# Four quads fetched by single rows instead of three, and taken first in their block

### Which function is being tuned?

```python
emb = emb_tables[f_idx, x_sparse]
lin = lin_tables[f_idx, x_sparse]
linear_logit = lin.sum(axis=1)
s = emb.sum(axis=1)
fm_logit = 0.5 * ((s * s).sum(axis=-1) - (emb * emb).sum(axis=(1, 2)))
h = jnp.concatenate([emb.reshape(emb.shape[0], F * D), x_dense], axis=1)
h = jax.nn.relu(h @ W0 + b0)      # 845 -> 1024
h = jax.nn.relu(h @ W1 + b1)      # 1024 -> 512
h = jax.nn.relu(h @ W2 + b2)      # 512 -> 256
dnn_logit = (h @ Wout + bout)[:, 0]
return jax.nn.sigmoid(linear_logit + fm_logit + dnn_logit)
```

### What was edited?

Four quads are fetched by single rows, (4, 5), (4, 9), (4, 13) and (4, 15): 304 rows by the sync engine, 208 by ScalarE, in batches of 16, the first two of them in block 0 ahead of the square of the sum. Quads fetched by rows come directly behind the tail slice in their block, on VectorE and on TensorE, and there ahead of the second layer of the block before. VectorE also finishes a block's small sums (`finish_part`) and copies the third layer's bias one block later than before.

```diff
--- before.py
+++ after.py
@@ -16,15 +16,27 @@
 QUADS = 6
 SLICES = QUADS + 1
 TAIL_SLICE = QUADS
-ORDER = [TAIL_SLICE] + list(range(QUADS))
 BLOCKS = 16
 RING = 4
 QUARTERS = P // BLOCK
-BY_ROW = ((4, 7), (4, 11), (4, 15))
+BY_ROW = ((4, 5), (4, 9), (4, 13), (4, 15))
 LOADED = 32
 BATCHES = len(BY_ROW) * P // LOADED
-SP_ROWS = [(unit * P + a, n) for unit in range(3) for a, n in ((0, 32), (32, 32), (64, 32))]
-ACT_ROWS = {2 * n + 1: (n // 2 * P + 96 + n % 2 * 16, 16) for n in range(6)}
+SP_ROWS = [(unit * P + a, n) for unit in range(4) for a, n in ((0, 32), (32, 32), (64, 16)) if unit < 3 or a < 64]
+ACT_ROWS = {0: [(80, 16), (96, 16)], 1: [(112, 16)]}
+ACT_ROWS |= {2 + n: [(P + n // 3 * P + 80 + n % 3 * 16, 16)] for n in range(6)}
+ACT_ROWS |= {8 + n: [(3 * P + 64 + n * 16, 16)] for n in range(4)}
+
+
+def slice_order(b):
+
+    early = [q for q in range(QUADS) if (q, b) in BY_ROW]
+    return [TAIL_SLICE] + early + [q for q in range(QUADS) if q not in early]
+
+
+def slices_before(b):
+
+    return 1 + sum((q, b) in BY_ROW for q in range(QUADS))
 
 
 def gather_order():
@@ -251,8 +263,9 @@
             row_ids(1, slice(FIRST, GATHERS))
             nc.vector.memset(s_sq[:], 0.0).then_inc(zeroed, 1)
 
-            def turn_quads(n, quads):
-                for q in quads:
+            def turn_quads(n, places):
+                for i in places:
+                    q = slice_order(n)[i]
                     if (q, n) in BY_ROW:
                         dve.wait_ge(row_landed[BY_ROW.index((q, n))], P * 16)
                     else:
@@ -296,7 +309,7 @@
                                         ).then_inc(x_ready[n + h], 1)
 
             turn_pair(0)
-            turn_quads(0, range(QUADS))
+            turn_quads(0, range(1, SLICES))
             dve.wait_ge(spread_loaded, 16)
             dve.wait_ge(opened, 2)
             nc.vector.tensor_copy(l1_out, l1_bias).then_inc(l1_biased, 1)
@@ -311,13 +324,18 @@
                     nc.vector.transpose(h1_t[:, n, part_ * M1 // 2:(part_ + 1) * M1 // 2, :],
                                         r1[:, n, part_ * P:(part_ + 1) * P].rearrange("p (c i) -> p c i", i=BLOCK)
                                         ).then_inc(h1_t_ready, 1)
-                if more:
+                if n > 0:
+                    dve.wait_ge(dnn_ready, n)
+                    nc.vector.tensor_copy(l2_out, l2_bias).then_inc(l2_biased, 1)
+                    finish_part(n - 1)
+                if more:
+                    early = slices_before(n + 1)
                     if n % 2 == 0 and n + 2 < BLOCKS:
                         turn_pair(n + 2)
-                    turn_quads(n + 1, [0])
+                    turn_quads(n + 1, range(1, early + 1))
                 sum_block(n)
                 if more:
-                    turn_quads(n + 1, [1])
+                    turn_quads(n + 1, [early + 1])
                 dve.wait_ge(l1_done, n + 1)
                 nc.vector.tensor_scalar(r2[:, n, :], l1_out, 0.0, None, ALU.max).then_inc(r2_ready, 1)
                 dve.wait_ge(r2_ready, n + 1)
@@ -325,16 +343,14 @@
                                     ).then_inc(h2_t_ready, 1)
                 if more:
                     nc.vector.tensor_copy(l1_out, l1_bias).then_inc(l1_biased, 1)
-                    turn_quads(n + 1, [2])
+                    turn_quads(n + 1, [early + 2])
+                else:
+                    finish_part(n)
                 dve.wait_ge(l2_done, n + 1)
                 nc.vector.scalar_tensor_tensor(r3[:, n, :], l2_out, 0.0, out_weight, ALU.max, ALU.mult,
                                                accum_out=dnn[:, n:n + 1]).then_inc(dnn_ready, 1)
                 if more:
-                    dve.wait_ge(dnn_ready, n + 1)
-                    nc.vector.tensor_copy(l2_out, l2_bias).then_inc(l2_biased, 1)
-                finish_part(n)
-                if more:
-                    turn_quads(n + 1, [3, 4, 5])
+                    turn_quads(n + 1, range(early + 3, SLICES))
 
         @block.tensor
         def _(pe):
@@ -346,7 +362,7 @@
 
             def l0_slices(n, places):
                 for i in places:
-                    k = ORDER[i]
+                    k = slice_order(n)[i]
                     rows_ = TAIL if k == TAIL_SLICE else P
                     if n == 0:
                         pe.wait_ge(w0_loaded[k], 16)
@@ -420,17 +436,18 @@
             l0_slices(0, range(SLICES))
             for n in range(BLOCKS):
                 more = n + 1 < BLOCKS
-                if more:
-                    l0_slices(n + 1, [0])
+                early = slices_before(n + 1)
+                if more:
+                    l0_slices(n + 1, range(early))
                 l1_all(n)
                 if more:
-                    l0_slices(n + 1, [1, 2])
+                    l0_slices(n + 1, range(early, early + 2))
                 if n > 0:
                     logits(n - 1)
                 sum_features(n)
                 l2_all(n)
                 if more:
-                    l0_slices(n + 1, [3, 4, 5, 6])
+                    l0_slices(n + 1, range(early + 2, SLICES))
             logits(BLOCKS - 1)
 
         @block.scalar
@@ -464,13 +481,15 @@
                 nc.scalar.activation(quad_squares[:, n], quad_rows[:, :, n, 0:D], ACT.Square,
                                      accum_out=quad_sq[:, n:n + 1]).then_inc(squares_ready, 1)
                 if n == 0:
+                    for first, count in ACT_ROWS.get(n, []):
+                        fetch_rows(act, mybir.EngineType.Activation, first, count)
                     act.wait_ge(zeroed, 1)
                 else:
                     sigmoid(n - 1)
                 act.wait_ge(s_done, n + 1)
                 nc.scalar.activation(s_sq[0:BLOCK, cols[n]], s_out, ACT.Square).then_inc(s_sq_ready, 1)
-                if n in ACT_ROWS:
-                    fetch_rows(act, mybir.EngineType.Activation, *ACT_ROWS[n])
+                for first, count in ACT_ROWS.get(n, []) if n > 0 else []:
+                    fetch_rows(act, mybir.EngineType.Activation, first, count)
             sigmoid(BLOCKS - 1)
```

### What does the profiler show before the change?

How to read it: one execution, slowest core, us unless ns; L and a number is a source line. 1 busy time by engine, 2 the same in 40 slices (tenths; PEclk the granted TensorE clock), 3 DMA queues, 4 the chain that set the end, 5 groups by cost and what they waited for, 6 DMA issues and landing times.

```text
span 140.1 us, 8427 instructions
## 1 busy us (share of the span) xinstructions
PE 103.9 (74%) x3472; PEld 90.5 (65%) x3472; DVE 69.6 (50%) x376; ACT 16.0 (11%) x82; POOL 95.7 (68%) x105
## 2 busy tenths in 40 slices
PE   2004955979797989698979797979696895989762
PEld 1003834868786878686878686867585673877652
DVE  1502152226483648364847383646565462656461
ACT  0000410010103010301030103010211030020210
POOL 0677877778777787777777777777777777787000
PEclk9999996589999999999999999999999999999999
DMA  0789999111111111112111111111111111111000
GB/s 6 188 272 394 376 363 295 39 15 22 20 17 23 22 15 20 17 17 22 20 16 20 16 20 22 19 18 15 20 19 20 16 17 19 17 19 19 10 5 1
DMA packets 7465, 8.72 MB, mean 62 GB/s; under 512 B 3158, under 2 KB 5543, under 8 KB 7427
## 3 DMA queue, kind: packets, MB, share of 16 engines
q10 hardware_dynamic: 3047, 6.33, 13.3%
q0 software_dynamic: 3232, 1.71, 10.9%
q1 hardware_dynamic: 1148, 0.15, 0.8%
HBM read 8.18 MB, written 0.00 MB: 58 GB/s over the span
## 4 chain that ended last, share of the span: by engine, by line
POOL 60%; issue 21%; PE 10%; DMA 4%; DVE 4%; POOLq 0%; ACT 0%; DVEq 0%
POOL quad_rows L205 55%; POOL pair_rows L205 5%; PE ps L381 4%; PE ps L357 4%; DMA quad_rows<-table,row_id 2%; DMA slot<-slots 2%; PE ps L393 1%; DVE h_t L311 1%; DVE r L308 1%; DVE r L330 0%; DVE x_t L261 0%; DVE part L288 0%; DVE part L280 0%; DVE h_t L324 0%; DVE r L322 0%
## 5 line engine op out<-in xcount | busy, mean ns | idle before, releaser
L205 POOL DMA_INDIRECT quad_rows<-table,row_id x93 | 87.8, 944 | 28.4 <-issue 28.4
L357 PE MATMUL ps<-w_sb,x_t 128*32 128x128 f32 (+1 forms) x1792 | 64.3, 285 | 24.8 <-DVE x_t L261 15.3
L357 PEld LDWEIGHTS ps<-w_sb,x_t 128*32 128x32 f32 (+1 forms) x1792 | 50.7, 114 | 32.7 <-DVE x_t L261 19.7
L381 PE MATMUL ps<-w_sb,h_t 128*32 128x128 f32 x1024 | 33.3, 282 | 6.9 <-DVE h_t L311 3.6
L381 PEld LDWEIGHTS ps<-w_sb,h_t 128*32 128x32 f32 x1024 | 28.7, 113 | 11.4 <-issue 9.7
L261 DVE STREAM_TRANSPOSE x_t<-quad_rows 128x32 f32<-128x32 f32 x96 | 16.7, 191 | 13.6 <-DMA quad_rows<-table,row_id 11.9
L308 DVE TENSOR_SCALAR r<-ps 128x128 f32<-128x128 f32 x32 | 8.7, 272 | 15.7 <-PE ps L357 15.7
L393 PE MATMUL ps<-w_sb,h_t 128*32 128x64 f32 x512 | 11.3, 225 | 0.9 <-DVE h_t L324 0.6
L205 POOL DMA_INDIRECT pair_rows<-table,row_id x8 | 7.7, 961 | 5.6 <-DVE row_id L238 3.5
L322 DVE TENSOR_SCALAR r<-ps 128x128 f32<-128x128 f32 x16 | 4.6, 286 | 13.0 <-PE ps L381 13.0
L311 DVE STREAM_TRANSPOSE h_t<-r 128x128 f32<-128x128 f32 x32 | 10.0, 312 | 1.1
(11 more groups left out here) (38 smaller groups left out, 47.2 us busy)
## 6 DMA issues: line engine op xcount, KB each, us to landing
quad_rows<-table SPq DMA_DIRECT2D x288, 0.1 KB
w_sb<-w ACTq DMA_DIRECT2D x7, 512.0 KB, 10.2
w_sb<-w ACTq DMA_DIRECT2D x2, 1024.0 KB
quad_rows<-table ACTq DMA_DIRECT2D x96, 0.1 KB
quad_rows<-table,row_id POOLq DMA_INDIRECT x93, 2.7
w_sb<-w ACTq DMA_DIRECT2D x1, 312.0 KB
pair_rows<-table,row_id POOLq DMA_INDIRECT x8, 3.9
spread<-spreads ACTq DMA_DIRECT2D x1, 128.0 KB, 11.1
```

Source lines behind the costliest of these rows:

```text
L205: pool.indirect_dma_start(out=dst, out_offset=None, in_=table, in_offset=bass.IndirectOffsetOnAxis(ap=row_id[:, at:at + 1], axis=0),).then ...
L357: mm = nc.tensor.matmul(in_quarter(l0_out[n % 2][half], j), x_t[0:rows_, k, cols[n]], quarter(w0_sb[0:rows_, k, :], j)[:, some], start=(i ...
L381: mm = nc.tensor.matmul(in_quarter(l1_out, j), h1_t[:, n, c, :], quarter(w1_sb[:, c, :], j), start=False, stop=(c == M1 - 1), skip_group_c ...
```

### What were the times without the change?

| | before |
| --- | --- |
| device time, median of 3 | 142.52 us (142.24 to 142.69) |
| profiled execution | 141.94 us, span 140.1 us |
| TensorE matmul busy | 103.9 us, 74% of the span |
| VectorE busy | 69.6 us, 50% |
| ScalarE busy | 16.0 us, 11% |
| GpSimd busy | 95.7 us, 68%, the 101 gathers among it |
| chain that ended last | GpSimd 60%, issue 21%, TensorE 10%, DMA 4%, VectorE 4% |
| mean granted clock of TensorE | 0.976 of full speed |

### What happened to the run time?

The kernel became slower: 146.41 us (median of 4 runs, 145.28 to 147.0) against 142.38 us for the kernel before in the same measurement. The prediction was 142.9 us, with a range to 144.1 us. The profiled execution of the changed kernel took 145.28 us, span 143.5 us.

What follows compares the result with a forecast made beforehand. GpSimd's gathers bound it to about block 13, then TensorE and VectorE alternating. Second layer 1.4 us late, less 0.5 us and 0.3 us, made +0.6 us, less a little for faster sync issue: 142.9 us, between 141.0 and 144.1 us.

Steps and rivals of the forecast that it cites:

- the sync engine issues its last row at about 125.4 us: Sync engine: sixteen more rows at 0.39 us a row add 6.3 us to 119.1 us, so the last is issued about 125.4 us.
- this row needs 2.2 us to land: Sync engine's last row, of quad (4, 15): lands 2.2 us after issue, as the first transfer did, at 127.6 us.
- gathers land as before: GpSimd's gathers up to about block 13: 1.25 us each, the last quad of block 13 landing 3.32 us after issue.
- one gather less lets the last blocks start 1.25 us earlier: GpSimd up to about block 13: one gather taken out, so the last three blocks could start 1.25 us earlier.
- the late row holds the second layer of block 14: Block 14's second layer stands behind quad (4, 15) and begins at about 128.3 us, 1.4 us later than before.
- the rest behind it is shorter: From block 14's second layer to block 15's first ReLU: one slice fewer saves 0.5 us of 6.2 us.
- the forecast gain of 0.3 us: Last block's end: moving the small sums out of it gives back some 0.3 us.
- ScalarE's rows just fit into its blocks: ScalarE issues rows in nearly every block, at a cost near a block's length, expected to just fit.
- The other side: If the last row lands by 126 us, saved gather, shorter VectorE order and shorter end give about 140.6 us.

### Why was the prediction wrong?

The main cause: 112 more single rows, fetched by ScalarE beside the sync engine's, made everything land late, and the kernel took 146.4 us where 142.9 us were forecast. Gathers landed 7.2 us after issue instead of 2.7 us, and the last single row 4.7 us after its issue instead of 1.4 us. With half of ScalarE's rows left out and the order and the other rows kept, the kernel took 142.9 us, gathers landed after 3.1 us and the last row after 1.4 us. With 112 unused rows added to the new order with three quads, it took 144.85 us instead of 141.64 us, and gathers landed after 6.9 us instead of 2.9 us.

How the rows do this shows in the times at which semaphores were increased, as the trace of the changed kernel records them. These are the increments of the semaphore of quad (4, 15) (us; the last ten), with the last recorded increment of each gather marked G:

```
129.05G 129.22 129.40 129.58 129.77 129.97G 130.14 130.32 130.50 130.68G 130.86 131.04 131.22 131.40G 131.58G
```

Rows and gathers take turns in one line, one every 0.18 us, and it runs like this without a gap from 126.7 us on. The last packet of a row started at 127.40 us, and its semaphore was full 3.8 us later. In the kernel before, the same record ends less evenly, and 0.43 us behind the last row's packet, which started at 120.03 us:

```
118.85 119.09 119.27 119.49 119.51 120.14 120.47
```

Of a gather's 16 increments only one stands in that line. Over the gathers issued after 40 us whose 16 increments are all in the trace, the 15th came 2.7 us after issue at the median (2.4 us in the kernel before) and the 16th after 7.4 us (2.8 us before).

One completion in 0.18 us is at most 5.5 a us. An estimate of what is asked, from the rows: in the changed kernel 304 rows in 120 us, 208 rows in 99 us and a gather each 1.25 us, so 2.5, 2.1 and 0.8, together 5.4 a us. In the kernel before it is 2.6, 1.3 and 0.8, together 4.6; with half of ScalarE's rows 4.5. So the change went from below that limit to the limit itself, where a queue forms that does not drain until ScalarE stops: ScalarE issued its last row at 117.8 us, a gather issued at 120.1 us still took 7.1 us, and the last one, issued at 127.6 us, took 4.0 us. That completions are what is full is read from this beat; what sets the 0.18 us is not shown.

The Trainium skill, page "DMA: Bandwidth & Descriptors", section "Why a DMA increments its semaphore by 16 and not by 1", states that a DMA from the sync engine or ScalarE runs on the lowest-numbered k of the core's 16 engines, while a GpSimd DMA posts an increment on all 16. In the trace each row is one packet of 132 bytes, as with k = 1. By that, every single row of both queues completes on one and the same engine, and each gather waits for that engine too. The trace agrees: one increment of a gather comes 4.5 us later than before, the other 15 within 0.3 us of before, at the median. The records do not name the engine. The run with added rows agrees too, as gathers that had nothing to do with them landed 4.0 us later (6.9 against 2.9 us).

Step by step:

- That the sync engine issues its last row at about 125.4 us: it was 126.5 us. Held, 1.1 us short.
- That this row needs 2.2 us to land, and that gathers land as before: the row needed 4.7 us, and gathers 7.2 us instead of 2.7 us. This is the step that failed. The 2.2 us were those of the first transfer of the kernel, and the last row of the kernel before took 1.4 us; neither holds once ScalarE asks for 112 rows more. With the measured issue and landing, the row is there at 131.2 us instead of 127.6 us, and the second layer of block 14 begins at 132.0 us instead of the forecast 128.3 us, 3.7 us later.
- That one gather less lets the last blocks start 1.25 us earlier: the last gather left 1.3 us earlier, but its last increment came at 131.6 us instead of 131.3 us.
- That the late row holds the second layer of block 14, because its quad is now taken first: it did, but VectorE waited only 0.77 us for it, as late gathers had held the engines before. With this quad back in its old place that layer still began at 129.8 us, where 125.6 us were forecast without the late row, and the kernel took 144.7 us, as then a late gather held the end.
- That the rest behind it is shorter: from the begin of that layer to the first ReLU of block 15 it took 4.9 us, where 5.7 us were forecast and 6.2 us stood before. The mechanism held; the gain was 0.8 us larger than its term. From that ReLU to the end of the span it took 6.6 us instead of 7.0 us, close to the forecast gain of 0.3 us.
- That ScalarE's rows just fit into its blocks: its issuing did, with no wait of VectorE or TensorE on it. What was left out is that each of these rows also has to complete, in the line that the gathers use. No term of the sum stood for that.
- The other side, 140.6 us if the last row came early: with half of ScalarE's rows and the quad in its old place it was 141.3 us. That outcome needed fewer rows, not only an earlier last one.

### What carries over to other kernels?

Count the completions that DMA queues are asked for in a us, not only the time of the engines that issue them: single rows on two queues and the gathers of a third were fine at 4.6 a us, and at 5.4 the gathers were late by 4.5 us. A landing time read in one kernel does not hold for a kernel that asks for more completions. Adding transfers that nobody uses to the old kernel is a cheap way to see what a change asks of the DMA engines before it is built, and what comes late should not be put first in a fixed order.

### What did the runs show of the hardware?

- Transfers of 132 bytes slowed each other through their number, at 19 GB/s in all: gathers from 2.7 to 7.2 us, by 112 rows more on ScalarE and 16 on the sync engine.
- Single rows and the last increments of gathers completed one after the other, 0.18 us apart, in the changed kernel from 126.7 to 131.6 us. The other 15 increments of a gather were there 2.7 us after issue at the median.
- The busy share of the DMA engines and the landing did not go together. In the one execution profiled with ScalarE's batches moved off the weights the share was 0.15, as in the kernel before (0.16), and gathers still landed after 5.7 us.
- TensorE's granted clock fell to its lower level, 1.2 GHz, behind gaps that late gathers left. In the changed kernel VectorE waited 1.44 us for a gather until 51.9 us; TensorE stood idle 1.01 us until 52.2 us and 1.71 us until 54.9 us. Its granted clock was 0.50 from 55 to 57 us, and the 64 matmuls of the next second layer took 2.92 us, where the kernel before has 1.96 us.
